# First x loads, mean-path products, low halves and bias steps in another order, on eight cores

### What is the reference?

```python
def _L0_conv_ref(x, ...):             # x: group-normalised
    xs = cycle_shift_vertical(x, 2)   # channel c moves by (-2,-1,0,1,2,1,0,-1)[c % 8] rows, zeros come in
    x_h = xs @ w_h + b_h
    x_w = x_h
    x_c = x @ w_c + b_c
    a = jnp.mean(x_h + x_w + x_c, axis=(1, 2))
    a = gelu(a @ w_r1 + b_r1) @ w_r2 + b_r2
    a = softmax(a.reshape(B, C, 3).transpose(2, 0, 1), axis=0)
    return (x_h * a[0] + x_w * a[1] + x_c * a[2]) @ w_p + b_p

def _L1_conv_ref(x):                  # x: group-normalised
    s = box_sum(x, 2, 5)              # along W
    num = box_sum(s * s, 3, 20)       # along C
    d = box_sum(box_sum(x * x, 2, 5), 3, 20)
    return num / (d * norm)           # norm: taps of the window along W

x = x + _L0_conv_ref(_gn(x), ...)     # _gn: 32 groups of channels, over all pixels
x = x + _L1_conv_ref(_gn(x))
```

### What was edited?

It does five things. SyncE loads all seven chunks of x ahead of every weight, and w_c and the constants `ones` ahead of `blob`. TensorE runs both branch products at the start, ahead of the group moments; ScalarE copies both out behind the reads. GpSimd writes the low half of four chunks of the first image (reads 0, 1, 3, 5), where it wrote six; VectorE writes those of reads 2 and 4 during the reads, and that of read 6 in a new item `low` behind the first fold. The low halves of w_r2 and w_p are written by VectorE (`part:0`, `part:1`), in one instruction that also scales, where ScalarE scaled and GpSimd subtracted; ScalarE writes the high half of w_r2 ahead of the pads. VectorE's bias steps (u, u2, u16) stand behind the gated weights, and the bias product behind the first fold.

```diff
@@ -410,8 +410,8 @@
         s_wlo = sem("weights_low_written")
         s_x0 = [sem(f"first_x_loaded{c}") for c in range(CHUNKS)]
         s_x = [sem(f"x_loaded{s}") for s in range(2)]
-        s_wsc = sem("weights_scaled")
-        s_pl = sem("first_x_low_written")
+        s_pl = sem("first_x_low_written_by_pool")
+        s_dl = sem("last_x_low_written")
         s_hi = sem("x_high_written")
         s_pf = sem("x_low_and_stats_written")
         s_sh = [sem(f"shifted_loaded{s}") for s in range(SLOTS)]
@@ -482,8 +482,8 @@
 
 
 
-        ROUND_READ = ("read:0 read:1 read:2 read:3 read:4 read:5 read:6 moments0 lost norm0 hidden gate bias",)
-        ROUND_FOLD = ("fold:0 fold:1 fold:2 fold:3 fold:4 fold:5",)
+        ROUND_READ = ("read:0 read:1 read:2 read:3 read:4 read:5 read:6 moments0 lost norm0 part:0 hidden part:1 gate",)
+        ROUND_FOLD = ("fold:0 low bias@-1 fold:1 fold:2 fold:3 fold:4 fold:5",)
         ROUND_FIRST = (
             "project:0.0 keep:0.0 read:0 project:0.1 keep:0.1 project:0.2 keep:0.2 read:1",
             "project:1.0 keep:1.0 read:2 project:1.1 keep:1.1 project:1.2 keep:1.2",
@@ -528,7 +528,8 @@
         PARTED = [(wr2, wr16[:, 0, :], wr16[:, 1, :]), (wp_in, wp16[:, :, 0, :], wp16[:, :, 1, :])]
         EARLY = 2
         BY_ACT = 1
-        BY_POOL = (0, 1, 2, 4, 5, 6)
+        BY_POOL = (0, 1, 3, 5)
+        LATER = CHUNKS - 1
 
         block = ctx.enter_context(nc.Block())
 
@@ -563,12 +564,14 @@
                 eng.wait_ge(s_pf, CHUNKS)
                 eng.wait_ge(s_pl, len(BY_POOL))
                 shift(eng, 0, 1, moves, ready)
+            elif what == "low":
+
+                eng.wait_ge(s_dl, 1)
+                shift(eng, 0, 2, moves, ready)
             elif what == "hidden":
 
                 eng.wait_ge(s_pad, i + 2)
                 shift(eng, i + 1, 0, moves, ready)
-                if i < 0:
-                    shift(eng, 0, 2, moves, ready)
             elif what == "shift":
 
                 eng.wait_ge(s_pf, CHUNKS * (i + 2))
@@ -590,15 +593,13 @@
             def load_w(dst, src, ready):
                 sp.dma_start(dst, src.rearrange("(t p) n -> p t n", p=P)).then_inc(ready, 16)
 
-            for c in range(4):
+            for c in range(CHUNKS):
                 load_x(c)
             load_w(wh_in, whT, s_w)
             load_w(wr1, w_r1, s_w)
-            for c in range(4, CHUNKS):
-                load_x(c)
+            load_w(wc[:, :, :], wcT, s_wc)
+            sp.dma_start(one16[:, :].bitcast(f32), ones).then_inc(s_one, 16)
             sp.dma_start(cst[:, :], blob).then_inc(s_const, 16)
-            sp.dma_start(one16[:, :].bitcast(f32), ones).then_inc(s_one, 16)
-            load_w(wc[:, :, :], wcT, s_wc)
             for n, b in enumerate((b_h, b_c, b_p)):
                 sp.dma_start(cols[:, n, :], b.rearrange("(t p) -> p t", p=P),
                              allow_slow_non_contiguous=True).then_inc(s_bias, 16)
@@ -724,12 +725,6 @@
                         pool.wait_ge(s_hi, c + 1)
                         nc.gpsimd.tensor_tensor(x_chunk(0, READS[c], 1), first_x[c], x_chunk(0, READS[c], 0),
                                                 ALU.subtract).then_inc(s_pl, 1)
-                elif what == "norm0" and i < 0:
-
-                    for n, (src, hi, lo) in enumerate(PARTED):
-                        pool.wait_ge(s_wsc, n + 1)
-                        pool.wait_ge(s_whi, n + 1)
-                        nc.gpsimd.tensor_tensor(lo, src, hi, ALU.subtract).then_inc(s_wlo, 1)
 
                 shifts(pool, what, c, n, i, REST_MOVES, s_shr)
 
@@ -749,11 +744,6 @@
             def part_high(n):
                 src, hi, _ = PARTED[n]
                 nc.scalar.activation(hi, src, ACT.Copy, scale=WS).then_inc(s_whi, 1)
-
-            def part_scale(n):
-
-                src, _, _ = PARTED[n]
-                nc.scalar.activation(src, src, ACT.Copy, scale=WS).then_inc(s_wsc, 1)
 
             def branch(s, dst, f):
 
@@ -767,7 +757,8 @@
                     img = i + 1
                     rstd_start(act, s_v0, s_l0, s_r0, var0, lnv0, rs0, img)
                     if img == 0:
-                        branch(1, r_c, 1.0)
+                        act.wait_ge(s_w2, 16)
+                        part_high(0)
 
                     act.wait_ge(s_padv, img + 1)
                     if img:
@@ -785,10 +776,8 @@
                         ins = nc.scalar.copy(sh[a:b, 0, 2 * FULL, 1:2], padv[a:b, KT + FULL, part:part + 1])
                     ins.then_inc(s_pad, 1)
                     if img == 0:
-                        for n, loaded in enumerate((s_w2, s_wp)):
-                            act.wait_ge(loaded, 16)
-                            part_high(n)
-                            part_scale(n)
+                        act.wait_ge(s_wp, 16)
+                        part_high(1)
                 elif what == "norm1":
                     rstd_start(act, s_v1, s_l1, s_r1, var1, lnv1, rs1, i - 1)
                 elif what == "gate":
@@ -797,6 +786,7 @@
 
                     act.wait_ge(s_g, i + 2)
                     act.wait_ge(s_pf, CHUNKS * (i + 2))
+                    act.wait_ge(s_pl, len(BY_POOL))
                     act.wait_ge(s_ws, 16)
                     act.wait_ge(s_wc, 16)
                     for kt in range(KT):
@@ -827,6 +817,7 @@
                     if img and c == 0:
 
                         act.wait_ge(s_pl, len(BY_POOL))
+                        act.wait_ge(s_dl, 1)
                         act.wait_ge(s_pf, CHUNKS)
                     if img and not staged(img, d):
 
@@ -837,6 +828,7 @@
                     nc.scalar.copy(x_chunk(img, d, 0), x_loaded(img, c)).then_inc(s_hi, 1)
                     if i < 0 and c == CHUNKS - 1:
                         branch(0, r_h, 2.0)
+                        branch(1, r_c, 1.0)
                 elif what == "keep":
 
                     m = KT * c + n
@@ -944,10 +936,21 @@
                         e, a = (0, 0) if d == 0 else (2, CPX - 2 * W)
                         ins = nc.vector.tensor_reduce(rows[:, :, e:e + 2], src[:, :, a:a + 2 * W].rearrange(
                             "p t (r w) -> p t r w", w=W), AX.X, ALU.add)
-                    if img or c not in BY_POOL:
+                    if img or c not in (*BY_POOL, LATER):
                         dve.wait_ge(s_hi, m + 1)
                         ins = nc.vector.tensor_tensor(x_chunk(img, d, 1), src, x_chunk(img, d, 0), ALU.subtract)
                     ins.then_inc(s_pf, 1)
+                elif what == "low":
+
+                    d = READS[LATER]
+                    dve.wait_ge(s_hi, CHUNKS)
+                    nc.vector.tensor_tensor(x_chunk(0, d, 1), first_x[LATER], x_chunk(0, d, 0),
+                                            ALU.subtract).then_inc(s_dl, 1)
+                elif what == "part":
+
+                    src, hi, lo = PARTED[c]
+                    dve.wait_ge(s_whi, c + 1)
+                    nc.vector.scalar_tensor_tensor(lo, src, WS, hi, ALU.mult, ALU.subtract).then_inc(s_wlo, 1)
                 elif what == "lost":
 
                     img = i + 1
@@ -1042,13 +1045,6 @@
                                                    ALU.mult).then_inc(s_g, 1)
                     dve.wait_ge(s_g, i + 2)
 
-                    step(nc.vector.tensor_tensor(u[:, :], gA[:, :], cols[:, 0, :], ALU.mult))
-                    step.then(nc.vector.tensor_tensor(u2[:, :], gB[:, :], cols[:, 1, :], ALU.mult))
-                    step.then(nc.vector.tensor_tensor(u[:, :], u[:, :], u2[:, :], ALU.add))
-                    step.then(nc.vector.tensor_copy(u16[:, :, 0], u[:, :]))
-                    step(nc.vector.tensor_tensor(u16[:, :, 1], u[:, :], u16[:, :, 0], ALU.subtract))
-                    step.end()
-
                     for kt in range(KT):
                         dve.wait_ge(s_gh, NF * (i + 1) + kt + 1)
                         nc.vector.scalar_tensor_tensor(gated_h[:, kt, 1, :], wh[:, kt, 0:NH], gA[:, kt:kt + 1],
@@ -1063,6 +1059,13 @@
                         dve.wait_ge(s_gh, NF * (i + 1) + KT + kt + 1)
                         nc.vector.tensor_tensor(gated_c[:, kt, 1, :], wcg[:, kt, :], gated_c[:, kt, 0, :],
                                                 ALU.subtract).then_inc(s_gl, 1)
+
+                    step(nc.vector.tensor_tensor(u[:, :], gA[:, :], cols[:, 0, :], ALU.mult))
+                    step.then(nc.vector.tensor_tensor(u2[:, :], gB[:, :], cols[:, 1, :], ALU.mult))
+                    step.then(nc.vector.tensor_tensor(u[:, :], u[:, :], u2[:, :], ALU.add))
+                    step.then(nc.vector.tensor_copy(u16[:, :, 0], u[:, :]))
+                    step(nc.vector.tensor_tensor(u16[:, :, 1], u[:, :], u16[:, :, 0], ALU.subtract))
+                    step.end()
                 elif what == "bias":
                     dve.wait_ge(s_b, i + 2)
 
@@ -1222,6 +1225,8 @@
 
             pe.wait_ge(s_w, 16 * 2)
             branch(0, wh_in)
+            pe.wait_ge(s_wc, 16)
```

(4 more changed lines are left out.)

### Where does the old version spend its time?

How to read it: one execution, slowest core, us unless ns; L and a number is a source line. 1 busy time by engine, 2 the same in 40 slices (tenths; PEclk the granted TensorE clock), 3 DMA queues, 4 the chain that set the end, 5 groups by cost and what they waited for, 6 DMA issues and landing times.

```text
span 379.0 us, 3897 instructions; the slowest of 8 cores (368.0 to 379.6 us)
## 1 busy us (share of the span) xinstructions
PE 275.9 (73%) x1214; PEld 134.7 (36%) x1214; DVE 294.7 (78%) x500; ACT 161.5 (43%) x240; POOL 165.1 (44%) x156
## 2 busy tenths in 40 slices
PE   0137079899999999659699889779953627666790
PEld 0137045444444555224243434334511213222340
DVE  3684864765664496889999999999779999999740
ACT  3344353433331463224535353635336455545470
POOL 7574820321103613236254532253277146795571
PEclk9999999988888888866778888998985758589996
DMA  7988213574301127001124130112200022022242
GB/s 208 310 249 201 83 36 86 155 185 128 96 37 59 60 80 239 15 22 52 27 70 136 25 121 16 73 52 95 88 0 16 12 90 80 8 88 88 86 145 76
DMA packets 31409, 35.02 MB, mean 92 GB/s; under 512 B 6868, under 2 KB 31164, under 8 KB 31388
## 3 DMA queue, kind: packets, MB, share of 16 engines
q1 hardware_dynamic: 28700, 33.57, 29.5%
q0 software_dynamic: 2688, 1.21, 1.3%
HBM read 13.46 MB, written 9.63 MB: 61 GB/s over the span
## 4 chain that ended last, share of the span: by engine, by line
DVE 42%; PE 28%; issue 8%; DMA 8%; ACT 5%; SPq 3%; POOL 2%; POOLq 0%; ACTq 0%; DVEq 0%
PE ps_m L1313 21%; DVE sums L1145 9%; DVE sums L1137 6%; DVE rec L1168 4%; DVE hl L1145 4%; DMA low<-in_xT 4%; DVE edge L1161 3%; DVE hl L1137 3%; DMA hl<-sums 2%; PE ps_num L1282 2%; SPq L588 2%; DVE st L1101 2%; DVE xg L682 2%; POOL x1T L720 2%; DMA xin<-in_xT 2%
## 5 line engine op out<-in xcount | busy, mean ns | idle before, releaser
L1313 PE MATMUL ps_m<-hl,w 128*128 128x448 f16 (+1 forms) x378 | 93.8, 401 | 2.9 <-DVE w L1089 2.9
L1313 PE MATMUL ps_m<-sh,w 128*128 128x448 f16 (+3 forms) x294 | 71.9, 391 | 10.9 <-ACT x1T L850 6.0
L545 POOL DMA_DIRECT2D sh<-hl x84 | 40.5, 489 | 78.4 <-PE ps_m L1313 70.0
L702 POOL TENSOR_TENSOR low<-sums 128x1392 bf16<-128x1392 f32 x14 | 35.4, 2525 | 66.9 <-ACT sums L874 38.7
L1313 PEld LDWEIGHTS ps_m<-hl,w 128*128 128x128 f16 x378 | 40.8, 108 | 48.8 <-issue 5.4
L1313 PEld LDWEIGHTS ps_m<-sh,w 128*128 128x128 f16 (+1 forms) x294 | 30.1, 105 | 45.0 <-ACT x1T L850 8.3
L850 ACT ACTIVATE x1T<-ps_m,yb 128x448 f32<-128x448 f32 x36 | 22.7, 630 | 53.3 <-PE ps_m L1313 47.5
L1101 DVE BATCH_NORM_STATS2 st<-x1T 128x6 f32<-128x448 f32 x36 | 22.1, 622 | 27.2 <-ACT x1T L850 27.0
L881 ACT ACTIVATE rec<-ps_den,tinyc 128x448 f32<-128x448 f32 x42 | 26.4, 628 | 22.5 <-POOL x1T L720 10.2
L1215 PE MATMUL ps_den<-hl,cst 128*128 128x448 f32 x24 | 14.8, 707 | 24.4 <-ACT rec L881 15.6
L1168 DVE SCALAR_TENSOR_TENSOR rec<-ps_num,rec 128x448 f32<-128x448 f32 x42 | 25.7, 611 | 8.7 <-ACT rec L884 6.9
(11 more groups left out here) (175 smaller groups left out, 466.2 us busy)
## 6 DMA issues: line engine op xcount, KB each, us to landing
out_xT<-x1T SPq DMA_DIRECT2D x11, 672.0 KB, 3.3
xin<-in_xT SPq DMA_DIRECT2D x9, 672.0 KB, 5.3
sh<-hl SPq DMA_DIRECT2D x84, 56.0 KB, 2.4
sums<-in_xT SPq DMA_DIRECT2D x4, 672.0 KB, 12.9
hl<-sums SPq DMA_DIRECT2D x3, 672.0 KB, 6.0
sh<-hl SPq DMA_DIRECT2D x56, 28.0 KB, 2.2
sh<-hl POOLq DMA_DIRECT2D x84, 14.0 KB, 2.1
out_xT<-xin SPq DMA_DIRECT2D x2, 672.0 KB, 3.4
```

The lines of the kernel that those rows point to most:

```text
L545: eng.dma_start(sh[row:row + EACH, SLOT[c], parts, 2:2 + CPX], hl[place:P:SHIFT_PERIOD, tiles, src_parts, a:a + CPX]).then_inc(ready[SLOT[ ...
L702: nc.gpsimd.tensor_tensor(buffer(done)[1][:, q, :, :].rearrange("p t n -> p (t n)"), flat, high(flat), ALU.subtract).then_inc(s_lo, 1)
L1313: last = nc.tensor.matmul(ps_m[m % 2][:, 0:CPX + e], w16[0:k_rows, i, f, wpart, n * P:(n + 1) * P], rhs, start=(t == 0), stop=(t == len(te ...
```

### How long did it take before?

| | |
|---|---|
| time, median of 3 runs | 374.89 us (374.88 to 374.99) |
| time of the profiled execution, span of its slowest core | 379.6 us (core 2; the page gives the span as 379.0 and the cores as 368.0 to 379.6) |
| TensorE, matmuls busy | 275.9 us (73%) |
| VectorE busy | 294.7 us (78%) |
| ScalarE busy | 161.5 us (43%) |
| GpSimd busy | 165.1 us (44%) |
| DMA | 35.02 MB, mean 92 GB/s |

### Faster or slower?

The kernel now needs 1.1% more time.

The changed kernel takes 379.13 us (median of 4 runs, 378.71 to 380.46), the kernel before 374.94 us beside it: a ratio of 1.0107, with a 95% interval of 1.0082 to 1.0132. It is slower by 3 to 5 us, where a gain of 3.5 us was forecast.

The account below looks back on a forecast made before the run. The prediction took the serial prologue before the folds (start 49.95 us) to set the end: -4.4 + 0.4 + 2.2 - 1.6 - 0.2 = -3.6 us at the folds, nearly all kept, 371.4 us. Range 369.5 to 373.6 us.

Parts of the forecast that it names:

- leave the path to the gated weights: about 0.2 us: Prologue ahead of the folds: VectorE's bias steps no longer stand before the gated weights, a gain of about 0.2 us.
- VectorE held off by GpSimd's two subtractions of weight halves: Mean path in the prologue: the 4.55 us f16 step waits on GpSimd; moving the subtractions to VectorE saves about 4.4 us.
- the moments' product was put 2.2 us later: Prologue on TensorE: branch products now ahead of the group moments end at 32.8, where the moments' product stood at 30.63.
- 4.16 + 4.13 us: Start of TensorE's work: times taken for the two branch products, run from 24.5 to 32.8 us.
- The other terms: Prologue: hidden product no longer waits for the second branch product, some 1.6 us back; VectorE's second weight half adds about 0.4 us.
- The moments themselves: Prologue: x arrives some 2.5 us earlier, and the group moments are ready by about 27 us.
- Nearly all kept: From the folds to the end: nearly all of the 3.6 us won at the folds lasts, giving 371.4 us.
- The way to slower that was named: Loads: weights behind x land 4 to 5 us later than taken, moments wait, time near 376 us; slower given 0.08.

### Why was the prediction wrong?

**The main cause.** The bias steps, five small VectorE steps that write what TensorE's bias product reads, were moved behind the gated weights in code that both images run. For the first image that is near the folds; for the second it is inside the projections of the first, where TensorE's bias product stands, in its fixed order, ahead of the last projection. TensorE waited there 4.7 us instead of 0.5 us, and the sixteen matmuls behind the wait took 6.1 us instead of 3.2 us at a granted clock of 0.50 (core 0; as means of the cores 5.0 instead of 0.3 us of wait, and 2.1 us more from the bias product to the first fold product). With the five steps put back, and the rest of the change kept, the kernel took 371.88 us instead of 379.13 us; with only the bias part of the change it took 384.03 us beside 375.39 us.

**The step that failed** is the one that said the bias steps "leave the path to the gated weights: about 0.2 us". It looked at the first image alone, and it asked only who runs sooner when five small steps on VectorE go, not who waits for what they write. The second place where the same item runs, between 110 and 137 us, does not appear in it: the list of rounds names `gate` and `bias` twice, and the second time there are projections behind them. In place of 0.2 us won, the bias part alone lost 8.6 us (384.03 - 375.39).

**What held.** An f16 step of one column that took 4.55 us was read as VectorE held off by GpSimd's two subtractions of weight halves, worth 4.4 us. With only those subtractions moved to VectorE, no step of that chain was held and the kernel took 370.69 us, 4.7 us less than before. The step itself is not what was slow: on six of the eight cores another small step of the same chain was held for the same 4.5 us. The Trainium skill, "SBUF — State Buffer", section "Who interferes with whom", says that a VectorE instruction with two SBUF inputs contends with a GpSimd instruction that reads SBUF, and that the ports they share are an exclusive lock. The trace agrees that the step waits, but it waited past the end of GpSimd's first subtraction (42.34 us) to that of the second (44.66 us; the step ended at 44.69 us), so the price was both instructions.

**The terms that were off in size.** The folds started 5.4 us earlier and not 3.6 us, because the moments' product was put 2.2 us later and came 0.3 us later (30.24 against 29.93 us, means of the cores). The branch products, now ahead of it, were put at 4.16 + 4.13 us; the first took 4.16 us, but the second, run right behind it, 2.44 us on core 3, and their weights landed 0.9 us sooner than taken. The other terms came out near their size: from the moments' product to the hidden product 1.3 us went (1.6 forecast), and from there to the folds 4.4 us (4.2 forecast). The moments themselves, forecast for about 27 us, were ready at 25.2 instead of 29.8 us, since x came 3.1 us earlier and a small moments' step, which GpSimd had held for 2.5 to 2.7 us, took 0.17 us; none of these 4.6 us was won, since their product stands behind both branch products in TensorE's order.

"Nearly all kept" was wrong too: of 5.4 us at the folds 3.0 us were left at the first projection. That is mostly the bias steps again. With the five steps put back, 3.9 us of 4.5 us were kept; with only GpSimd's two subtractions moved to VectorE the folds came 4.4 us earlier and the first projection 4.6 us; with only the bias part of the change the folds started where they did and the first projection came 1.7 us later. In the changed kernel TensorE waits 0.42 us in front of the bias product that now sits between the first two folds, and the granted clock stays at 0.50 until about 52 us there:

```profile
35.00:52.00 17.00, 8.64 (x64) 5.04 (x64) 13.54 (x46) 7.39 (x18) 4.08 (x9) 0.50 0.22 59
52.00:57.00 5.00, 5.00 (x33) 3.11 (x32) 2.46 (x5) 1.64 (x4) 1.64 (x4) 0.99 0.27 85
```

These are stretches of core 3 of the changed kernel (granted clock third from the end). A fold product takes 0.34 us at 0.50 (nine in 3.04 us) and 0.17 us at the higher level (eighteen in 3.09 us). The level rose 8.3 us after the first fold product in the changed kernel, 5.4 us with the five steps put back, 4.5 us in the kernel before and 4.1 us with only the two subtractions moved, where the folds start 4.4 us earlier too (means of the cores): an earlier start alone does not cost the gain. How a wait of 0.42 us comes to go with so late a rise is not shown; with only the bias part of the change it was late on five cores of eight. The Trainium skill, "TensorE: Matmul & The Clock Gate", Part 1, puts the rule as "the default state is throttled, and activity releases the throttle"; the two idle stretches of this case, 4.71 us ahead of the first folds and 4.67 us ahead of the second image's bias product, each followed by matmuls at 0.50, agree.

**The way to slower that was named** (weights that land late behind x) did not come. The last weights for the branch products came at 23.69 us on core 3, where 24.4 us had been put.

**The sum, corrected.** 3.0 us won at the first projection and 6.3 us lost at the second image's gates make 3.3 us slower; the measured difference is 4.2 us, with an interval of 3.1 to 4.9 us (0.0082 and 0.0132 of 374.94).

**What stays open.** The new order of the loads, of the branch products and of the low halves of x was never run alone. With the whole change but its bias steps put back the kernel took 371.88 us, with only the low halves of the two weights moved to VectorE 370.69 us; the intervals of the two ratios overlap (0.9878 to 0.9945, 0.9831 to 0.9918), so whether those parts cost about a microsecond or nothing is not settled. At the first projection the former stands 0.8 us later (57.1 against 56.3 us); its bias product sits between the first two folds and not ahead of them.

### What carries over to other kernels?

Before a step is moved behind others on its engine, list who waits for what it writes, and at every place where the same code runs: an engine that takes its work in a fixed order loses not the step but all that stands behind the wait. Price a wait of TensorE with the matmuls behind it: here 4.2 us of waiting cost another 2.9 us at the lower clock (core 0). And where a step of one column takes microseconds, look for a long instruction of another engine that ends at the same moment, and compare cores, since the step that is held need not be the same on each: moving GpSimd's two was worth 4.7 us.

### What did the runs show of the hardware that was not expected?

The two branch products are the same work, eighteen records of f32 matmuls of 96 columns. Apart from each other they took 4.15 and 4.13 us (core 0 of the kernel before); back to back the second took 2.17 to 3.6 us on the cores of the changed kernel. Partway through it the pace doubles. On core 3 (stretch, its length, busy us of PE and PEld in these products, granted clock, DMA share, GB/s):

```profile
23.69:27.64 3.95, 3.95 (x18) 3.95 (x19) 1.00 0.77 224
...
28.17:30.09 1.92, 1.91 (x17) 1.75 (x16) 1.00 0.99 216
```

One record follows the other after 0.213 us up to there and after 0.112 us from there, about the ratio of the clock's two levels. The 1.00 of the first row is no level: the trace's first record of a granted clock, the full level, begins at 28.18 us on this core, and on all eight cores it begins within 0.2 us of the change of pace. So the second product ran partly at the higher level, behind the first; the two that stood apart on core 0 of the kernel before kept the slow pace to their ends. A granted clock of 1.00 ahead of the first record is not to be read as full speed.

The step of VectorE that GpSimd held was not the same on every core: in the kernel before the hold cost 4.5 to 4.75 us on all eight, at a step of a polynomial on six and at the f16 step behind it on two.
